# Half-height fifth products of key and value tiles side by side, and image products in four parts of the array

### What does this kernel compute?

```python
q_in = x @ Wq + _lora(x, q_down, q_up, q_alpha)
org_ctx, ipa_ctx = context[:, :end, :], context[:, end:, :]      # 252 and 4 tokens, 192 features
k_in = org_ctx @ Wk + _lora(org_ctx, k_down, k_up, k_alpha)
v_in = org_ctx @ Wv + _lora(org_ctx, v_down, v_up, v_alpha)
out = _attention(q_in, k_in, v_in)                               # 16 heads of 64
out_ipa = _attention(q_in, ipa_ctx @ Wk_ipa, ipa_ctx @ Wv_ipa)
out = out + IPA_SCALE * out_ipa
return out @ Wo + bo + _lora(out, o_down, o_up, o_alpha)
```

### What was edited?

A new tile `ctx_up` holds the rest of the context's high part in partitions 64 to 127 (copied by ScalarE). The fifth product of a tile then needs 64 rows only: `keys_end` and `values_end` issue it either from partitions 0 to 63 (`lower`) or from 64 to 127, and two of them stand next to each other in TensorE's queue. The first two key tiles are made in two stages. The image products are four single ones in four column groups, and their two halves are added later: for the keys by a product with a stacked identity (`pick`) in place of a transpose, for the values by VectorE (`image_sum`). In odd steps an output product stands behind the transposes.

```diff
+            def rest_up(t):
+                act.wait_ge(S["ctx_in1"], 16 * (t + 1))
+                act.activation(ctx_up[t][CR:P], ctx_rest, ACT.Copy).then_inc(S["ctx_up_ready"], 1)
...
             ctx_high(0)
             merge("k", 0)
             rest_high(0)
+            first_keys_low(slice(0, 1), slice(0, 2 * P))
+            rest_low(0)
             merge("k", 1)
-            rest_low(0)
-            first_keys_low()
+            first_keys_low(slice(1, 2), slice(0, 2 * P))
+            first_keys_low(slice(0, 2), slice(2 * P, HALF))
+            first_statistics()
+            merge("q", 0)
             first_norm()
-            merge("q", 0)
             merge("q", 1)
...
-                for k in range(CK):
-                    for a in range(2):
-                        m = pe.matmul(ipa_bank[h][a * IMAGE:(a + 1) * IMAGE], ipaT[:, k, :], w_ipa[h][:, a, k, :], start=(k == 0), stop=(k == CK - 1))
+                for a in range(2):
+                    for k in range(CK):
+                        at = (2 * a + k) * IMAGE
+                        m = pe.matmul(ipa_bank[h][at:at + IMAGE], ipaT[:, k, :], w_ipa[h][:, a, k, :], start=True, stop=True)
...
+            def keys_end(i, lower):
+                t, h, n, p = group(i)
+                rows, src = (slice(0, CR), ctx_re[t]) if lower else (slice(CR, P), ctx_up[t])
...
+                pe.matmul(key_bank(i)[:], wk_lo[rows, 1, h * P:(h + 1) * P], src[rows], start=False, stop=True).then_inc(S["k_full"], 1)
...
+            def values_end(j, lower):
...
+                rows, src = (slice(0, CR), ctx_re[t]) if lower else (slice(CR, P), ctx_up[t])
...
+                pe.matmul(value_bank(j)[:], src[rows, tile * P:(tile + 1) * P], wv_lo[rows, 1, half_of(n)], start=False, stop=True).then_inc(S["v_full"], 1)
...
-            keep_busy(5, pv_bank)
+            keep_busy(8, pv_bank)
             lora_product("k", 0)
+            keep_busy(1, pv_bank)
             lora_product("k", 1)
-            keep_busy(7, pv_bank)
-            keys(0)
-            keys(1)
+            keep_busy(1, pv_bank)
+            keys(0, range(3))
+            keys(1, range(3))
+            keep_busy(3, pv_bank)
+            keys(0, (3,))
+            keys(1, (3,))
+            keys_end(0, True)
+            keys_end(1, False)
...
             keys(2)
+            keys(3, range(3))
             first_transposes()
-            keys(3)
+            keys(3, (3,))
+            keys_end(2, True)
+            keys_end(3, False)
             queries(0)
             values(0)
             values(1)
+            values_end(0, True)
+            values_end(1, False)
             image_products(0)
...
             values(2)
+            values_end(2, True)
             scores(0)
             values(3)
+            values(4)
+            values_end(3, True)
+            values_end(4, False)
...
-                if i + G < STEPS:
+                if i and i + G < STEPS:
                     values(i + G)
+                    keys_end(i + 3, True)
+                    values_end(i + G, False)
+                elif i + G == STEPS:
+                    keys_end(i + 3, True)
+                if i == 4:
+                    pv(i - 2)
                 if i % 2 == 0 and i:
-                    pv(i - 2)
                     pv(i - 1)
...
                 transposes(i)
+                if i % 2 and i != 3:
+                    pv(i - 1)
```

More of the change, by code:

```diff
@@ L105, in build @@
         warm = sb("warm", [P, 1])
+        pick = sb("pick", [2 * IMAGE, B * IPA])
         xn = sb("xn", [P, TILES, D])
@@ L154, in build @@
             ctx_re = [sb(f"ctx_re{i}", [P, TB * CTX], F32R, scope) for i in range(TILES)]
+            ctx_up = [sb(f"ctx_up{i}", [P, TB * CTX], F32R, scope) for i in range(TILES)]
             kT = [sb(f"kT{i}", [P, TB, CTX], F32, scope) for i in range(RING)]
@@ L167, in build @@
             yo = [sb(f"yo{i}", [P, D], F32, scope) for i in range(TILES)]
-        sb("a_space", [P, (3 * TILES * TB * CTX + RING * TB * CTX + 2 * KEY_TILES * G * P)])
+        sb("a_space", [P, (4 * TILES * TB * CTX + RING * TB * CTX + 2 * KEY_TILES * G * P)])
         qT = [sb(f"qT{i}", [P, G, TB, T]) for i in range(2)]
@@ L189, in build @@
             sb("b_weights_end", [P, 1276], F32, scope)
-            image = sb("image", [2 * IMAGE, ID], F32, scope)
+            image = sb("image", [4 * IMAGE, ID], F32, scope)
             ipaT = sb("ipaT", [CP, CK, IMAGE], F32, scope)
@@ L216, in build @@
             alpha_ready lora_full lora_merged wk_hi_ready wv_hi_ready wk_split wv_split
-            ipa_full ipa_done vipa_in0 vipa_in1
+            pick_ready ipa_full ipa_done image_ready vipa_in0 vipa_in1
             minus_half_ready rstd_ready ln_stats ln_aggr ln_var ln_step xn_ready xnT_full xnT_done
-            ctx_hi_ready ctx_lo_ready ctx_re_ready ctx_split k_full k_done v_full v_done q_full q_done kipa_done
+            ctx_hi_ready ctx_lo_ready ctx_re_ready ctx_up_ready ctx_split k_full k_done v_full v_done q_full q_done kipa_done
             s_full ipa_max shift_ready ipa_exp_done exp_done ipa_sum rinv_ready p_norm pt_full pt_done pv_full o_done
@@ L234, in build @@
         wo_bank = [bank[7], bank[1]]
-        lora_bank = dict(zip(MERGES, (bank[n] for n in (0, 1, 2, 3, 4, 5, 4, 5, 6, 7, 6, 7, 0, 1, 6, 7))))
-        ipa_bank = [bank[2], bank[7]]
+        lora_bank = dict(zip(MERGES, (bank[n] for n in (0, 6, 2, 3, 4, 5, 4, 5, 6, 7, 6, 7, 0, 1, 6, 7))))
+        ipa_bank, kipa_bank = [bank[2], bank[7]], [bank[3], bank[6]]
         t6, t7 = turn
@@ L294, in image_values @@
                 t, g = n // GROUPS, n % GROUPS
-                sp.wait_ge(S["ipa_done"], 2 * g + 1)
+                sp.wait_ge(S["image_ready"], g + 1)
                 sp.wait_ge(S["v_full"], G * n + 1)
@@ L300, in image_values @@
                 for b in range(TB):
-                    row = IMAGE + (t * TB + b) * IPA
+                    row = 2 * IMAGE + (t * TB + b) * IPA
                     sp.dma_start(v[g][P - IPA:P, 2 * b + 1, :], image[row:row + IPA, half_of(n)]).then_inc(S[f"vipa_in{g}"], 16)
@@ L337, in _ @@
             sp.wait_ge(S["ctx_split"], 1)
+            sp.wait_ge(S["ctx_up_ready"], 1)
             load_ctx(1, 0)
@@ L342, in _ @@
             sp.dma_start(factors["o"][:], d["lora_o"]).then_inc(S["ld_lora_o"], 16)
-            sp.wait_ge(S["wk_split"], 4)
+            sp.wait_ge(S["wk_split"], 5)
             sp.wait_ge(S["wv_split"], 3)
@@ L417, in key_columns @@
                 if p == 0:
-                    pool.wait_ge(S["ipa_done"], 2 * (n % GROUPS) + 2)
+                    pool.wait_ge(S["ipa_done"], 3 * (n % GROUPS) + 3)
                 wait(pool, S["s_full"], (i - RING) // 2 + 1)
@@ L473, in _, with weight_high @@
         def _(act):
-            def weight_high(key, h, hi, w, ready):
+            def weight_high(key, h, hi, w, ready, chunks=range(2)):
                 cols = slice(h * HALF, (h + 1) * HALF)
-                for k in range(2):
+                for k in chunks:
                     act.wait_ge(S["lora_merged"], nth(key, 2 * h + k))
                     act.activation(hi[:, k, cols], w[:, h, k], ACT.Copy).then_inc(S[ready], 1)
+            def rest_up(t):
+                act.wait_ge(S["ctx_in1"], 16 * (t + 1))
+                act.activation(ctx_up[t][CR:P], ctx_rest, ACT.Copy).then_inc(S["ctx_up_ready"], 1)
             def image_copy(h):
                 act.wait_ge(S["ipa_full"], 2 * h + 1)
-                act.activation(image[:, h * HALF:(h + 1) * HALF], ipa_bank[h][:2 * IMAGE], ACT.Copy).then_inc(S["ipa_done"], 1)
+                for start in (0, 2 * IMAGE):
+                    rows = 2 * IMAGE if start == 0 else IMAGE
+                    src = 0 if start == 0 else 3 * IMAGE
+                    act.activation(image[start:start + rows, h * HALF:(h + 1) * HALF], ipa_bank[h][src:src + rows], ACT.Copy).then_inc(S["ipa_done"], 1)
             def image_keys_copy(h):
                 act.wait_ge(S["ipa_full"], 2 * h + 2)
-                src = ipa_bank[h][:, 0:G * B * IPA].rearrange("p (h n) -> p h n", h=G)
+                src = kipa_bank[h][:, 0:G * B * IPA].rearrange("p (h n) -> p h n", h=G)
                 act.activation(kipa[:, G * h:G * h + G, :], src, ACT.Copy).then_inc(S["ipa_done"], 1)
@@ L593, in c_hq @@
                 act.activation(hqT[t][:, G * h:G * h + G], hq_bank[t][h][:].rearrange("p (k n) -> p k n", n=P), ACT.Copy).then_inc(S["hq_done"], 1)
-            weight_high("k", 0, wk_hi, a_wk, "wk_hi_ready")
+            weight_high("k", 0, wk_hi, a_wk, "wk_hi_ready", (0,))
+            rest_up(0)
+            weight_high("k", 0, wk_hi, a_wk, "wk_hi_ready", (1,))
             key_copy(0)
@@ L625, in _ @@
                 pt_copy(i)
+                if i == 2:
+                    rest_up(1)
                 if i % 2 and i < STEPS - 1:
@@ L722, in scale_alpha, with first_statistics @@
                 dve.tensor_scalar(alpha[:], alpha_in, 1.0 / RANK, None, ALU.mult).then_inc(S["alpha_ready"], 1)
```

(84 more changed lines are left out.)

### Where does the old version spend its time?

The page is one execution under the profiler, slowest core; times in us unless marked ns, Lnnn a source line. Parts: engine busy times, 40 slices in busy tenths (PEclk is TensorE's granted clock), DMA queues, the critical chain, the costliest instruction groups (busy, mean ns, idle before and its releaser), DMA issues.

```text
span 153.3 us, 3569 instructions; the slowest of 8 cores (152.2 to 153.3 us)
## 1 busy us (share of the span) xinstructions
PE 147.7 (96%) x1374; PEld 107.3 (70%) x1374; DVE 104.0 (68%) x287; ACT 73.9 (48%) x185; POOL 27.6 (18%) x42
## 2 busy tenths in 40 slices
PE   4998999999999999999999999999999999999993
PEld 1334684568478779686888778899648985678492
DVE  0148851998939599599995885872417977981882
ACT  3013273966628519485536481562134074455661
POOL 4301000630310032080720420000240032010100
PEclk9999999999999999999999999999999999999999
DMA  4799999999700048990000003303600340000002
GB/s 109 144 303 277 192 297 265 198 322 259 285 13 0 0 112 229 280 363 21 4 2 4 0 4 117 162 1 140 138 2 4 144 129 4 4 6 0 4 0 68
DMA packets 5303, 17.67 MB, mean 115 GB/s; under 512 B 1243, under 2 KB 1507, under 8 KB 4198
## 3 DMA queue, kind: packets, MB, share of 16 engines
q1 hardware_dynamic: 5286, 17.44, 40.2%
HBM read 16.06 MB, written 1.32 MB: 113 GB/s over the span
## 4 chain that ended last, share of the span: by engine, by line
PE 73%; issue 10%; DVE 7%; DMA 5%; ACT 1%; SPq 1%; POOL 0%; POOLq 0%; ACTq 0%
PE bank L1224 13%; PE bank L1197 12%; PE bank L1272 6%; PE bank L1240 5%; PE bank L1253 5%; DMA a_wk<-in_Wk 5%; PE bank L1164 5%; PE bank L1340 5%; PE bank L1280 5%; PE bank L1367 2%; PE bank L1139 2%; PE bank L1120 2%; PE bank L1437 1%; PE bank L1118 1%; PE bank L1444 1%
## 5 line engine op out<-in xcount | busy, mean ns | idle before, releaser
L525 ACT ACTIVATE pT<-bank 128x512 f32<-128x512 f32 x16 | 9.6, 598 | 14.8 <-PE bank L1253 14.8
L519 ACT ACTIVATE pr<-bank,negmax 128x252 f32<-128x252 f32 x32 | 14.7, 469 | 0.0
L503 ACT ACTIVATE v<-bank 128x512 f32<-128x512 f32 (+1 forms) x16 | 9.6, 597 | 9.1 <-PE bank L1224 6.1
L429 POOL TENSOR_TENSOR w_q<-w_raw,w_unit 128x1024 bf16<-128x1024 f32 x4 | 8.1, 2015 | 31.4 <-DVE pr L811 31.4
L494 ACT ACTIVATE kT<-bank 128x504 f32<-128x504 f32 x16 | 9.5, 594 | 7.1 <-PE bank L1197 7.0
L795 DVE TENSOR_REDUCE negmax<-bank 128x2 f32<-128x504 f32 x16 | 10.7, 672 | 0.0
L445 POOL TENSOR_TENSOR rstd<-var,minus_half 128x1 f32<-128x1 f32 (+1 forms) x4 | 2.4, 612 | 43.5 <-DVE var L690 34.3
L810 DVE TENSOR_SCALAR pr<-pr,rinv 128x252 f32<-128x252 f32 x32 | 9.8, 349 | 0.6
L1253 PE MATMUL bank<-ident,pr 128*128 128x128 f32 x64 | 10.0, 279 | 0.0
L1272 PEld LDWEIGHTS bank<-pT,v 128*64 128x64 f32 x256 | 8.1, 138 | 2.6 <-issue 2.2
L817 DVE COPY oT<-bank 128x256 f32<-128x256 f32 x8 | 3.3, 418 | 9.8 <-PE bank L1272 9.8
(11 more groups left out here) (168 smaller groups left out, 346.2 us busy)
## 6 DMA issues: line engine op xcount, KB each, us to landing
w_ipa<-in_W_ipa SPq DMA_DIRECT2D x2, 768.0 KB, 17.5
a_wq<-in_Wq SPq DMA_DIRECT2D x2, 512.0 KB, 14.0
a_wv<-in_Wv SPq DMA_DIRECT2D x2, 512.0 KB, 13.3
a_wo<-in_Wo SPq DMA_DIRECT2D x1, 1024.0 KB, 8.5
w_raw<-in_w_fc SPq DMA_DIRECT2D x1, 1024.0 KB, 8.2
w_raw<-in_w_proj SPq DMA_DIRECT2D x1, 1024.0 KB, 10.9
b_wq<-in_b_Wq SPq DMA_DIRECT2D x1, 1024.0 KB, 8.5
b_wk<-in_b_Wk SPq DMA_DIRECT2D x1, 1024.0 KB, 11.6
```

Source lines behind the costliest of these rows:

```text
L503: act.activation(v[j // G % 2][0:m, j % G, :], value_bank(j)[0:m, :], ACT.Copy).then_inc(S["v_done"], 1)
L519: m = act.activation(pr[q][:, b, 0:ORG], s_view[q][:, b, 0:ORG], ACT.Exp, bias=negmax[q][:, 0, b:b + 1], accum_out=sums[q][:, 0, b:b + 1])
L525: act.activation(pT[i % 2][:], pt_bank[:].rearrange("p (v n) -> p v n", n=P), ACT.Copy).then_inc(S["pt_done"], 1)
```

### How long did it take before?

| what | before |
| --- | --- |
| time, median of 3 runs | 154.84 us |
| the profiled execution's own time | 155.09 us |
| its span on the slowest core | 153.3 us |
| TensorE matmul busy | 147.7 us (96%) |
| VectorE busy | 104.0 us (68%) |
| ScalarE busy | 73.9 us (48%) |
| granted TensorE clock | 0.999 to 1.0 on all cores |

### Faster or slower?

| what | before | after |
| --- | --- | --- |
| time, median | 154.82 us | 160.88 us |
| the profiled execution's own time | 155.09 us | 160.65 us |
| span on the slowest core | 153.3 us | 158.9 us |
| TensorE matmul busy | 147.7 us (96%) | 152.5 us (96%) |
| VectorE busy | 104.0 us | 108.4 us |

A forecast was written before the change was run, and what follows sets the result against it. The prediction took TensorE's own queue as the bound: image products 1.5 us, loop pairs 0.7 net, start pairs 0.4 and start 0.6 sum to 3.2 us saved, less 0.2 for VectorE: 151.8 us, range 150.5 to 153.7.

The forecast's parts named there:

- TensorE was the path: From 13 us to beyond 100 us TensorE runs without a wait, so its own queue is the path there.
- products in different row parts overlap: Four 32-row products of 512 columns side by side took 1.07 us together, so half-height pairs should share the array.
- eleven pairs in the steps save 0.23 us each: In the loop, eleven pairs of half-height fifth products save 0.23 us each, 2.5 us, before the odd steps' loss.
- two more at the start 0.4 us together: The pairs of value tiles 0 and 1, and 3 and 4, also stand before tiled work: 0.4 us saved.
- the odd steps lose 0.3 us each: Two more tiled entries and exits in each of six odd steps cost 0.3 us, 1.8 us in all; 0.7 us left.
- the image products save 0.77 us per half: Four image products side by side cost 1.07 us instead of 1.84, saving 0.77 us per half, 1.5 us in all.
- the start gains 0.6 us: Only half of the 1.30 us split stands ahead of the first two tiles' last products: an estimated 0.6 us gained.
- VectorE's full stretch costs 0.2 us: Where VectorE is already busy 9.79 of 10 us, it can't follow a faster TensorE: some 0.2 us off the gain.
- The prediction's own way to a slower kernel: Near 155.6 us if each full/tiled change cost some 0.2 us and VectorE's full stretch made moved output products wait; slower: 0.08.

### Why was the prediction wrong?

The prediction was 151.8 us, 3 us faster; measured were 160.88 us, 6.1 us slower.

**The main cause.** The half-height pairs gained nothing, and the order of the steps that came with them cost more than it gave: with the fifth products at full height again and the order of the steps as before, the kernel took 156.70 us, so 4.2 of the 6.1 us lie there. TensorE was full in the steps before, so everything hung on the pitch of its products. A visit of its queue to the split array, measured with one and with two pairs of half-height products in it, costs about 0.27 us and 0.24 us for each pair. A single pair thus took 0.51 us (0.09 to enter, 0.42 to the next start), against 0.46 us for the two full products that it replaced. With the half-height products at full height again, one behind the other in the same places, the kernel took 159.59 us, 1.3 us less; with every pair issued twice it took 164.21 us, only 3.3 us more, where fifteen more times 0.42 us would have been 6.3. So the overlap is real, and what costs is paid once for a visit. The Trainium skill says in TensorEngine Tiling (Array Packing), section Tiling Modes, that changing the tiling mode drains the TensorE, other than changing the tile. The trace agrees as far as it goes: one pair between full products takes 0.51 us, two take 0.75, and the weight loads, which run 0.24 us ahead among full products, start only with their own group at each change.

**What came with the pairs** cost more than the pairs. A pair stands behind a key and a value tile, so the key tile ends a value tile later and its copy becomes visible; the output products were split over two steps (in odd steps one group stands behind the transposes), which keeps the next key tile from waiting for that copy. That made TensorE change between full and split twice more in an odd step: transposes of 0.35 us became 0.59, and output products of 1.08 us became 0.61 and 0.75, with 0.14 us of wait for the copy. With the output products of two steps together again, and the pairs kept, the kernel took 158.02 us, 2.9 us less: the largest single part of the loss, though the next key tile then waits 0.4 us in some odd steps.

Point by point:

- That TensorE was the path, and that products in different row parts overlap: right. The halves of a pair start within 0.01 us of each other.
- That eleven pairs in the steps save 0.23 us each, and two more at the start 0.4 us together: this is the step that failed. It priced the switch by the visible entry alone, 0.32 us in place of 0.24. The rest of the fixed cost lies between the pair's start and the next, 0.42 us. A pair ahead of full work lost 0.05 us. One ahead of output products, for which the prediction took the way in as paid anyway, took 0.43 us too and saved 0.04 us in place of 0.23.
- That the odd steps lose 0.3 us each to more changes between full and split: the mechanism was right, the size too small. Transposes and output products alone cost 0.52 us more there, 0.14 of it the wait for the key copy, which the sum did not have. From scores to scores two steps lost 0.58 us in place of gaining the 0.16 of the forecast (0.46 less 0.3).
- That the image products save 0.77 us per half: nearly right, 0.85 us. What took most of it back was put at nothing in the sum, without a reason: the image keys went from transposes, 0.35 us, to 32-bit products of 16 columns, 1.00 us.
- That the start gains 0.6 us: wrong in sign on the cores that count. Four cores began the low-rank products at 11.8 to 12.2 us, the others at up to 15.4 us, against 13.5 to 14.9 us before. On four cores TensorE's pitch stayed at that of 1.2 GHz until 13 us or later; before the change all cores left it between 11 and 13.2 us. With 16 filler products ahead of the first low-rank product in place of 8 all cores had the high level before it, and the two groups of spans were gone (157.0 to 158.5 us); but the fillers took their own time and the kernel still took 160.33 us. The Trainium skill, in TensorE: Matmul & The Clock Gate, Part 1, says that the throttled state is the default and activity releases it, and gives about half a microsecond by which the moment varies from run to run. That the level rises only after some work the cores here bear out, but the moments of one run lie much further apart, 5 to 6 us on four cores and 13 to 14.1 us on the others. What in the first products decides it was not isolated.
- That VectorE's full stretch costs 0.2 us: nothing shows it. The waits that came were for ScalarE's key copies and GpSimd's split of the value weights.
- The prediction's own way to a slower kernel, near 155.6 us if each change between full and split array cost some 0.2 us, named the right kind of cause and was given 0.08. A visit, one change in and one out, cost 0.27 us beside its pairs, some 0.14 us for each change, and the waits were for ScalarE's key copies, not for VectorE.

With full height and the order of the steps as before, 1.9 us are left, of which the profiled executions show 1.6. On the slowest core 0.73 us of these stand before the low-rank products, where TensorE left the lower clock level later than before. Another 0.63 us come up to the first transposes of the steps, where the chain passes through the image copies, their sum on VectorE and the value merges to GpSimd's split, for which TensorE stands idle for 0.35 us. About 0.24 us come in the steps, where ScalarE's copy of the context's rest (0.63 us) holds up a key copy. This is read from the traces; none of the three was tried by itself. Five of the eight cores, those where the clock rose early, ended at 151.0 to 152.4 us in this kernel, within or ahead of the spans before (152.2 to 153.3); three late ones set the time.

### What carries over to other kernels?

A split of the array is paid by the visit, not by the product: gather enough work of the same split behind one switch (here two pairs, 0.75 against 0.92 us), and count the switch from the last full product to the next full one. Work that is split in another way is no cheap neighbour: ahead of output products a pair took 0.43 us, as ahead of full work. Before a product is moved away from its tile, look at which copy and which bank wait for it; here the moves cost more than the products. And price all that a change of layout brings, such as a transpose that becomes a 32-bit product, not only the part that it makes shorter.

### What did the runs show of the hardware that I had not expected?

- A half-height product of 512 columns took 0.42 to 0.43 us to the next start, where a full product takes 0.23: in a pair ahead of transposes or of output products, and alone ahead of scores. A second pair behind the first added 0.24 us.
- The weights of a full product were loaded 0.24 us ahead of it, under the product before. Those of the first group after a change of the split were loaded only from the group's own start, with the loader idle for 0.17 to 0.36 us before.
- Four transposes of 128 columns took 0.35 us between full products, 0.41 behind scores, 0.53 between full products and output products, and 0.59 between a pair and output products.
- Four 32-bit products with 64 rows and only 16 streamed columns took 1.00 us, four transposes of the same output 0.35 us.
- Under one and the same program, cores of one chip reached the higher clock level 8 us apart. By the low-rank products that had made 3.5 us, and the spans ended 3.6 us apart (155.3 and 158.9 us). The granted clock read 1.00 on all of them in the stretch where one core's pitch was 0.43 us and another's 0.23 us.
